# Graph attention on one core: five steps in flight, clamped last node ranges, and a wait for seven gathers inside GpSimd's step

### What does this kernel compute?

```python
def _gat_layer(h_in, W, a_s, a_d, b, src, dst, n):
    Hh, Cc = a_s.shape
    h = (h_in @ W).reshape(n, Hh, Cc)
    alpha_s = jnp.sum(h * a_s, axis=-1)
    alpha_d = jnp.sum(h * a_d, axis=-1)
    e = jax.nn.leaky_relu(alpha_s[src] + alpha_d[dst], 0.2)
    m = jax.lax.stop_gradient(jax.ops.segment_max(e, dst, num_segments=n))
    ex = jnp.exp(e - m[dst])
    alpha = ex / jax.ops.segment_sum(ex, dst, num_segments=n)[dst]
    out = jax.ops.segment_sum(h[src] * alpha[:, :, None], dst, num_segments=n)
    return out.reshape(n, Hh * Cc) + b
...
h = jnp.maximum(_layernorm(x, axis=-1), 0.0)
h = gelu(_gat_layer(h, W0, a_src0, a_dst0, b0, src, dst, n))   # src, dst with the loops
h = gelu(_gat_layer(h, W1, a_src1, a_dst1, b1, src, dst, n))
return x + h
```

### Which lines change?

Five steps are in flight instead of four, with the same four buffers; the bodies of VectorE, ScalarE and TensorE are put in another order. The exponentials go to PSUM (`edge_w`) and are copied into the rows by ScalarE; VectorE's weighting reads them there, and its one-hot comparison reads the node numbers from PSUM (`numbers`). Ranges are clamped to the last 128 nodes, and the heir of a node is found by a full matrix, so that the padded table rows, the padded store of activations and the tail behind the last step go. GpSimd's wait between its seventh and eighth gather is now for the landing of the first seven.

```diff
-        table = [dram("table0", [NPAD, ROW], F32), dram("table1", [NPAD, ROW], F32)]
+        table = [dram("table0", [N, ROW], F32), dram("table1", [N, ROW], F32)]
...
+        carries = bank[1][:, 2 * P:2 * P + 2 * H]
+        edge_w = bank[2][:, 0:SLOTS * H]
+        numbers = bank[2][:, P:2 * P]
...
+        ROLES = 5
...
-                    body(*[None if j < skip or j >= n else Step(eng, L, r, rounds_, first + j, counts) for j in range(4)])
+                    body(*[None if j < skip or j >= n else Step(eng, L, r, rounds_, first + j, counts) for j in range(ROLES)])
...
-                            clamp = sp.value_load(steps_i[0:1, T_CLAMP, bass.ds(t.k, 1)], min_val=0, max_val=N - P)
                             sp.wait_ge(s["y_ready"], r * NB + u + 1)
                             nc.sync.sem_inc(loads_begun, 1)
-                            sp.dma_start(x_row[u][:], x[bass.ds(clamp, P), :]).then_inc(s["x2_landed"][u], 16)
+                            sp.dma_start(x_row[u][:], x[bass.ds(base, P), :]).then_inc(s["x2_landed"][u], 16)
...
                             if j == SLOTS // 2:
 
-                                pool.wait_ge(s["rowT_done"], t.done(2))
+                                pool.wait_ge(s["landed"][u], t.i * (16 * SLOTS) + 16 * (SLOTS // 2))
                                 nc.gpsimd.sem_inc(gathers_begun, 1)
...
             def exponentials(t):
                 act.wait_ge(s["fall_ready"], t.done(0))
-                nc.scalar.activation(G4[t.u][:, :, :, C].rearrange("p t h -> p h t"), fall[:], ACT.Exp).then_inc(s["w_ready"], 1)
+
+                nc.scalar.activation(edge_w.rearrange("p (t h) -> p h t", h=H), fall[:], ACT.Exp).then_inc(s["w_ready"], 1)
+                act.wait_ge(s["w_ready"], t.done(0))
+                nc.scalar.activation(G4[t.u][:, :, :, C], edge_w.rearrange("p (t h) -> p t h", h=H), ACT.Copy).then_inc(s["wcol_ready"], 1)
...
-                    act.dma_start(out[bass.ds(clamp, P), :], y_out[:]).then_inc(stored, 16)
-                    act.wait_ge(s["act_ready"], t.done(0))
-                    nc.scalar.sem_inc(stores_begun, 1)
-                    act.dma_start(act_pad[bass.ds(base, P), :], act_o[t.half][:]).then_inc(act_stored, 16)
+                    act.dma_start(out[bass.ds(base, P), :], y_out[t.half][:]).then_inc(stored, 16)
+
+            def act_body(stored_, finished, weighed, landed, known_):
+                if finished:
+                    shares(finished)
+                if weighed:
+                    exponentials(weighed)
+                if stored_:
+                    move_actT(stored_)
+                if weighed:
+                    weigh_last(weighed)
+                if stored_:
+                    store(stored_)
+                if finished:
+                    gelu(finished)
...
                 rows = G[t.u][:, t0:t1, :].rearrange("p t (h c) -> p (t h) c", h=H)
-                nc.vector.tensor_tensor(rows[:, :, 0:C], rows[:, :, 0:C], rows[:, :, C:C + 1].broadcast_to([P, (t1 - t0) * H, C]), ALU.mult
-                                        ).then_inc(s["weighted"][part], 1)
+                nc.vector.tensor_tensor(rows[:, :, 0:C], rows[:, :, 0:C], wide(edge_w[:, t0 * H:t1 * H], 2, C), ALU.mult
+                                        ).then_inc(s["weighted"][nth], 1)
...
-                nc.vector.tensor_tensor(onehot[t.half][:], wide(iota_f[:], 1, SLOTS), wide(dloc[:], 2, P), ALU.is_equal
+                nc.vector.tensor_tensor(onehot[t.half][:], wide(numbers, 1, SLOTS), wide(dloc[:], 2, P), ALU.is_equal
                                         ).then_inc(s["onehot_ready"], 1)
...
-            def node_means(t):
+            def node_totals(t):
                 S = bank[3 + t.half][:, 0:ROW].rearrange("p (h c) -> p h c", h=H)
                 dve.wait_ge(s["old_part_ready"], t.done(0))
                 nc.vector.tensor_tensor(total[:, :, 0:C + 1], old_part[:], S[:, :, 0:C + 1], ALU.add).then_inc(s["total_ready"], 1)
-                nc.vector.tensor_scalar(heir[:, 0:1], node_f[:], steps[:, F_HEIR, bass.ds(t.k, 1)], None, ALU.is_equal).then_inc(s["heir_ready"], 1)
+                nc.vector.tensor_scalar(heir[:], iota_f[:], steps[:, F_HEIR, bass.ds(t.k, 1)], node_f[:, 0:1], ALU.add, ALU.is_equal).then_inc(s["heir_ready"], 1)
+
+            def node_means(t):
...
+            def dve_body(stored_, finished, weighed, landed, known_):
+                if finished:
+                    node_shares(finished)
+                if weighed:
+                    falls(weighed)
+                if landed:
+                    take_values(landed)
+                    scan_runs(landed)
+                    run_maxima(landed)
+                    logits_of_edges(landed)
+                if finished:
+                    node_totals(finished)
+                if weighed:
+                    for nth in range(DVE_PARTS):
+                        weigh(weighed, nth)
+                if landed:
+                    scan_partitions(landed)
+                if finished:
+                    node_means(finished)
+                if known_:
+                    one_hots_of_nodes(known_)
+                    logit_parts(known_)
+                if landed:
+                    one_hots_of_edges(landed)
+                if finished:
+                    residual(finished)
 
             pipeline(nc.vector, dve_body)
-            dve.wait_ge(tail_landed, 32)
-            nc.vector.tensor_tensor(tail_y[:], tail_a[:], tail_x[:], ALU.add).then_inc(tail_ready, 1)
...
+            def pe_body(stored_, finished, weighed, landed, known_):
+                if stored_:
+                    transpose_act(stored_)
+                if landed:
+                    ends_to_rows(landed)
+                if weighed:
+                    hand_over(weighed)
+                    sum_up(weighed, 0)
+                    sum_up(weighed, 1)
+                if stored_:
+                    next_rows(stored_)
+                if weighed:
+                    sum_up(weighed, 2)
+                if landed:
+                    carries_back(landed)
+                if weighed:
+                    sum_up(weighed, 3)
+                if known_:
+                    logits_to_edges(known_)
```

More of the change, by code:

```diff
@@ L45, in two_layer_graph_attention @@
     HALF_STEPS = STEPS // 2
-    NPAD = N + P
     CAP = 20000.0
@@ L124, in two_layer_graph_attention @@
         until = sb("until", [HALF_STEPS, 2])
[L125 to L129, removed]
+        F_BASE, F_HEIR, F_CHUNK = range(3)
+        field = sb("field", [HALF_STEPS, 3, 2])
+        steps = sb("steps", [P, 3, 2 * STEPS])
+        T_CHUNK, T_BASE = range(2)
+        steps_i = sb("steps_i", [P, 2, 2 * STEPS], I32)
         quads_f = sb("quads_f", [P, 1])
@@ L196, in two_layer_graph_attention @@
         heir = sb("heir", [P, P])
+        no_heir = sb("no_heir", [P, 1])
         act_o = [sb(f"act_o{k}", [P, D]) for k in range(2)]
@@ L199, in two_layer_graph_attention @@
         row1 = sb("row1", [P, ROW])
[L200 to L203, removed]
+        y_out = [sb(f"y_out{k}", [P, D]) for k in range(2)]
         pad_ready, const_ready, cast_ready = sem("pad_ready"), sem("const_ready"), sem("cast_ready")
@@ L214, in two_layer_graph_attention @@
         stores_begun, carries_begun = sem("stores_begun"), sem("carries_begun")
-        zero_stored = sem("zero_stored")
-        tail_landed, tail_ready, tail_stored = sem("tail_landed"), sem("tail_ready"), sem("tail_stored")
+        numbers_ready = sem("numbers_ready")
         x_landed = [sem(f"x_landed{b}") for b in range(XB)]
@@ L244, in two_layer_graph_attention @@
         s["dst_landed"] = [sem(f"dst_landed{k}") for k in range(2)]
-        stored, act_stored = sem("stored"), sem("act_stored")
+        stored = sem("stored")
         from_one = [normed, hnT_done, rows_done, hnT_copied, rows_copied]
@@ L282, in landed @@
                 return self.i * each + each
+        ROLES = 5
+        assert ROLES == NB + 1
         def pipeline(eng, body):
@@ L287, in pipeline, with run @@
             for L in range(2):
-                def run(r, first, counts, n=4, skip=0):
-                    body(*[None if j < skip or j >= n else Step(eng, L, r, rounds_, first + j, counts) for j in range(4)])
+                def run(r, first, counts, n=ROLES, skip=0):
+                    body(*[None if j < skip or j >= n else Step(eng, L, r, rounds_, first + j, counts) for j in range(ROLES)])
                 counts = {}
-                for j in range(3):
-                    run(0, j - 3, counts, skip=3 - j)
+                for j in range(ROLES - 1):
+                    run(0, j + 1 - ROLES, counts, skip=ROLES - 1 - j)
                 with eng.Fori(0, rounds_) as r:
@@ L298, in pipeline @@
                 for j in range(NB):
-                    run(rounds_, j, counts, n=4 - j)
+                    run(rounds_, j, counts, n=NB - j)
         CONSTS, ALL_CONSTS = 9, 17
@@ L336, in _ @@
                 nc.sync.sem_inc(each, NB)
```

(108 more changed lines are left out.)

19 lines of the change are left out of this document (4 added, 15 removed).

### What does the profiler show before the change?

One profiled execution on the slowest core, in us unless ns is written; L12 is line 12 of the kernel. 1 busy time (PEld: TensorE's weight loads), 2 busy tenths in 40 slices (PEclk: granted clock), 3 DMA queues, 4 the chain that ended last, 5 costly groups with the idle time before them and its releaser, 6 DMA issues. The chain is left out here.

```text
span 5293.1 us, 63241 instructions
## 1 busy us (share of the span) xinstructions
PE 2789.5 (53%) x9790; PEld 1893.4 (36%) x9790; DVE 3470.9 (66%) x12389; ACT 2231.4 (42%) x6943; POOL 3357.5 (63%) x3189
## 2 busy tenths in 40 slices
PE   6455555555554555555544555545544555545554
PEld 5333333333333433333332333323333333333333
DVE  6466666666765766666655666667666667666666
ACT  4244444444444444444433344434434434434444
POOL 3476666666666666666646666666665666665664
PEclk9777777777777777777766777777767767777777
DMA  6444444444444444444434444444444444444443
GB/s 211 126 123 115 123 122 119 120 120 121 116 121 118 123 117 120 119 121 117 118 92 117 133 129 128 130 131 127 133 130 121 131 129 133 133 132 123 132 129 102
DMA packets 342319, 662.83 MB, mean 125 GB/s; under 512 B 99106, under 2 KB 211530, under 8 KB 341914
## 3 DMA queue, kind: packets, MB, share of 16 engines
q0 software_dynamic: 151056, 429.17, 30.8%
q1 hardware_dynamic: 128952, 172.16, 11.0%
q10 hardware_dynamic: 62018, 59.05, 3.3%
HBM read 597.44 MB, written 62.65 MB: 125 GB/s over the span
## 5 line engine op out<-in xcount | busy, mean ns | idle before, releaser
L505 POOL DMA_INDIRECT rows_all<-table,edge x3136 | 3316.5, 1058 | 1873.6 <-issue 1399.0
L1142 PE MATMUL bank<-rows_all,onehot 128*128 128x264 f32 x6272 | 1935.2, 462 | 35.5 <-remote 17.0
L1142 PEld LDWEIGHTS bank<-rows_all,onehot 128*128 128x128 f32 x6272 | 1398.0, 233 | 384.2 <-issue 109.0
L1116 PE MATMUL bank<-onehotT,logit_p 128*128 128x448 bf16 x896 | 370.7, 568 | 1264.4 <-issue 900.3
L576 ACT ACTIVATE rows_all<-rows_all 128x64 f32<-128x64 f32 x3584 | 876.7, 333 | 10.5 <-issue 6.7
L871 DVE TENSOR_TENSOR rows_all<-rows_all 128x768 f32<-128x768 f32 (+1 forms) x672 | 694.4, 1034 | 0.0
L1152 PE MATMUL bank<-total,heir 128*128 128x264 f32 x448 | 191.3, 516 | 866.9 <-DVE heir L994 438.6
L1116 PEld LDWEIGHTS bank<-onehotT,logit_p 128*128 128x128 bf16 x896 | 97.1, 127 | 1476.2 <-issue 1320.0
L612 ACT ACT_TABLE_LOAD x224 | 287.4, 1283 | 552.4 <-issue 462.7
L589 ACT ACTIVATE share<-node_d 128x8 f32<-128x8 f32 x224 | 46.7, 209 | 1036.8 <-DVE node_d L954 707.0
L893 DVE TENSOR_TENSOR onehot<-iota_f,dloc 128x1792 f32<-128x1792 f32 x224 | 453.8, 2026 | 0.3 <-remote 0.3
(11 more groups left out here) (165 smaller groups left out, 3524.7 us busy)
## 6 DMA issues: line engine op xcount, KB each, us to landing
dst_b<-dst_row SPq DMA_DIRECT2D x224, 448.0 KB
rows_all<-table,edge POOLq DMA_INDIRECT x3136
self_row<-table SPq DMA_DIRECT2D x224, 132.0 KB
table<-row ACTq DMA_DIRECT2D x113, 132.0 KB
x_row<-in_x_dram SPq DMA_DIRECT2D x112, 128.0 KB
out_dram<-y_out ACTq DMA_DIRECT2D x112, 128.0 KB
act_pad<-act_o ACTq DMA_DIRECT2D x112, 128.0 KB
table<-row ACTq DMA_DIRECT2D x24, 528.0 KB, 3.8
```

The lines of the kernel that those rows point to most:

```text
L505: nc.gpsimd.indirect_dma_start(out=G[u][:, j, :], out_offset=None, in_=table[L][0:N, :], in_offset=bass.IndirectOffsetOnAxis(ap=index[:, j ...
L1116: last = nc.tensor.matmul(bank[0][:, 0:SLOTS * SQ], logit_p[:, q * P:(q + 1) * P], of[:, q], start=(q == 0), stop=(q == QUADS - 1))
L1142: last = nc.tensor.matmul(bank[3 + t.half][:, 0:ROW], onehot[t.half][:, j, :], G[t.u][:, j, :], start=(j == 0), stop=(j == SLOTS - 1))
```

### How long did it take before?

| | |
|---|---|
| time, median of 3 runs | 5309.95 us (5261.03 to 5338.19) |
| the profiled execution, time / span | 5294.96 us / 5293.1 us |
| TensorE busy | 2789.5 us (53%) |
| VectorE (DVE) busy | 3470.9 us (66%) |
| ScalarE (ACT) busy | 2231.4 us (42%) |
| GpSimd (POOL) busy | 3357.5 us (63%) |
| mean granted TensorE clock | 0.73 |
| queue of the gathers (software_dynamic), share of 16 DMA engines | 30.8% |

### Did it help?

Change in run time: -4.0%.

The kernel after took 5,069.09 us (median of 10 runs, 5,056.29 to 5,091.91), the kernel before 5,295.49 us on the same chip: 0.9596 times, 95% interval 0.956 to 0.9631. Chips differ by some per cent, so that later runs are given as ratios to the kernel before on their own chip.

A forecast was written before the change was run, and what follows sets the result against it. The prediction took GpSimd's gathers and idle time to set each of 224 steps: 14 x (0.95 + 0.30) = 17.5, plus 2.6, plus about 1.0, gives 21.1 us; 224 x 21.1 + 246 = 4,970 us, between 4,700 and 5,290.

The forecast's parts named there:

- GpSimd needs 19.0 us of a step, and what ends its idle time is largely the late edge load: GpSimd's step: 14 x (1.058 + 0.30) = 19.0 us, plus 3.5 us idle, the extra idle ended largely by late edge loads.
- The wait in mid-step costs 2.6 us: GpSimd stops mid-step until its seventh gather has landed; estimated at 2.6 us a step from the edge load's delay.
- Reading weights and node numbers from PSUM saves up to 1.5 us a step: VectorE's PSUM reads end SBUF contention with gathers: 14 x (1.058 - 0.95) = 1.5 us a step at most.
- The new order issues the edge load earlier and gives stalls more slack: Bodies reordered: next edge load issued earlier, VectorE stalls such as before `reach` (367.7 us) get a step more of slack.
- The sum, 21.1 us a step: GpSimd's step after the change: 17.5 us of gathers and gaps, 2.6 of mid-step wait, about 1.0 of remaining stalls.
- The feared way to the other side: Gathers stay at 1.058 us, seventh lands 4.5 us after issue: 23.5 us a step, 5,510 us; slower by over 2%: 0.16.

### Why was the prediction right in time and sign, and wrong in what gave it?

The forecast was 4,970 us, between 4,700 and 5,290; measured were 5,069 us, 0.9596 times the kernel before (0.956 to 0.9631). The main cause of the gain is the one part of the change that the forecast had booked as a loss: GpSimd's wait, in the middle of its step, until the first seven gathers have landed. With that one line in the kernel before, in place of the wait that stood there, and nothing else changed, the kernel took 0.9574 times its time (0.9527 to 0.9621), the whole gain. With that line taken out of the kernel after, the gain was lost: 1.0103. TensorE's clock does not explain it: in the window from 3,000 to 3,800 us the mean granted clock was 0.72 before, 0.73 after and 0.74 with the pause alone, and TensorE's busy time in all was no shorter for it (2,789.5, 2,789.6 and 2,962.2 us).

What the wait does, as far as the traces show it: TensorE's signals to VectorE come late while gathers run in an unbroken row, and most come when GpSimd stops. In the kernel after without the wait, sums that ended behind the 10th of 14 gathers were signalled 7.5 us after their last matmul, behind the 13th 4.3 us; 167 of the 170 signalled over 1.5 us late were signalled in a stop of GpSimd, 2.7 us (median) after its last gather. VectorE idled 925.0 us in 144 such waits (291.9 in 60 with the wait). In the kernel before, VectorE's wait of this kind ahead of `reach`, its first operation on the carries (maxima that run on from partition to partition, which TensorE transposes back), was 367.7 us; with the pause alone it was 13.0 us. The pause took time that GpSimd had to spare: with it alone, GpSimd's idle time in the middle of a step rose from 0.4 to 2.8 us and that at the head of a step fell from 3.6 to 0.5 us. So GpSimd stops elsewhere, and 151 of 209 sums recorded ended in that stop.

That the late signals are what the pause takes away is read from these traces; no run delayed signals and nothing else, and none tried a pause of another length or at another gather. Nor does a pause always let them through: in the kernel before, 28 of 72 sums signalled over 1.5 us late were signalled while GpSimd was still at its gathers, and with pause and PSUM operands together in the old order 33 of 110 were signalled only after a whole pause had gone by. What holds the signals was not found.

Point by point:

- **GpSimd needs 19.0 us of a step, and what ends its idle time is largely the late edge load:** the rows were right, the reading of them was not. In neither kernel is GpSimd the limit: VectorE waited for gathered rows 51.2 us in all before and 67.6 us after. From the end of a step's last gather, and 2.6 us for its landing, to `value`, VectorE's first operation on the rows, they lay ready for a median of 18 us before and 19 us after. What ended GpSimd's idle time did not set the step, since GpSimd ran ahead.
- **The wait in mid-step costs 2.6 us:** this is the step that failed. The length was right (2.7 us on average), the sign was not: the wait lay in time that GpSimd had to spare, and gave 4.3% (put in alone) to 5.3% (5% more time when it was taken out; the two ratios are from different chips).
- **Reading weights and node numbers from PSUM saves up to 1.5 us a step:** the gathers did shorten, from 1,058 to 970 ns, 14 x 0.088 = 1.2 us. But in the old order this alone made the kernel slower, 1.0319 times before: the faster gathers let GpSimd run further ahead (rows lay ready for 24 us), and VectorE's wait for late signals ahead of `reach` rose to 758.7 us. What ScalarE's extra copy and the added waits cost there was not separated. In the new order it is needed: with the operands in SBUF the kernel after took 1.0131 times before, gathers took 1,162 ns and GpSimd did become the limit (1,312.5 us of waits for rows). The Trainium skill, "SBUF — State Buffer", section "SBUF: two separate sides", says that a VectorE operation with two SBUF inputs can lock a GpSimd operation that reads SBUF out of ports that they share. By that rule the gather beside the one-hot operation, which takes its indices from SBUF, should shorten, and the trace agrees: 1.62 us before, 0.94 after.
- **The new order issues the edge load earlier and gives stalls more slack:** the wait for edge loads did fall, from 415.6 to 37.3 us. VectorE's idle time ahead of `reach` went from 415.5 us to nothing, but 520.5 us came ahead of `weight`, its first operation that needs a finished sum. With pause and PSUM operands in both, the kernel after stands at 0.9596 and the old order at 0.9897, so order, clamped ranges and the dropped stores together give 3.0% there (across two chips). That about pays for the PSUM operands (0.9897 / 0.9574, 3.4% slower in the old order): pause alone and whole change come out level. The order was not tried apart from the clamped ranges and stores.
- **The sum, 21.1 us a step**, was met (21.3) by luck: it added up GpSimd's time, 20.3 us of gathers, gaps and pause in the trace, on an engine that did not set the step but had only 1.0 us to spare. The waits ahead of `weight` point to VectorE's chain through TensorE as what did.
- **The feared way to the other side**, gathers of 1.058 us and a pause of 4.5 us, 23.5 us a step, did not come: the gap is 2.7 us. Gathers of 1,072 ns with the pause, in the old order, made 22.0 us a step.

A cause that looked good and was not: the profile of before had 286 instruction packets and 198.5 us of VectorE's idle time at the head of its loop, the profile after 25 and none. Moving the old loops by 30 instructions brought the packets to 26 and left the time alone (0.9993); moving the new ones by 80 brought back 286 packets, at a cost of some 0.9% that is uncertain (0.9679 against 0.9596, on different chips). The Trainium skill, "Runtime: NRT & Kernel Launch", section "Instruction fetch mechanics", says that a taken branch to code outside the two pages that an engine holds has to fetch them before it goes on; the traces agree as far as the place of the loops alone switched the packets on and off.

### What carries over to other kernels?

Ask of every long idle time of a producer whether its buffers are full: if rows lie ready 18 us before use, the producer has time to spare, and a pause in it may be free, as long as it doesn't make the producer the limit. When an engine waits on a signal whose instruction ended long ago, look at what else runs at that moment; here it was a row of indirect gathers, and one wait in the middle of 14 was worth as much (0.9574) as the whole change with its new order (0.9596). Try such a line alone: parts of a change can cancel, as PSUM operands and new order did here.

### What did the runs show of the hardware?

- In the kernel after without the pause, TensorE's signals of finished sums came late while GpSimd issued indirect gathers back to back, one each 1.25 us (VectorE idled up to 10.0 us for one), and came 2.7 us (median) after the last of them ended. In the kernel after with weights and node numbers in SBUF, which has the pause, 183 of 209 sums recorded ended within the two gathers behind it, and their signals came after 0.01 us.
- Making the gathers faster (1,058 to 957 ns) by VectorE operands in PSUM, without a pause, went with 3.2% more time.
- Thirty more instructions ahead of VectorE's loops took the packets on the instruction queue from 286 to 26, and left the time alone (0.9993).
